# Four attention layers on one core: the small stages of the multi-head layers written in one go, with the third block in score bank 2

## What was changed

Each rider's three blocks are written in one step: blocks 0 and 1 in banks 0 and 1 as before, block 2 in bank 2 behind a wait for the second exponential of the step in progress. ScalarE copies the first two behind the first exponential of the rider's step and the third behind the second. Scores of banks 0 and 1 wait for the first copy, those of banks 2 and 3 for the second. The projection moves from step 9 to 8, the middle item from 12 to 11, and the invert, widen, normalise, residual and the GpSimd parts of the items are put a step earlier in their engines' programs. At the very end of the stage the three blocks of the last riders also go in one go.

```diff
-    DEN_STEP, WIDEN_STEP, Y_STEP, TR_STEP = 2, 6, 9, 14
-    ITEM_STEPS = (4, 12, 16)
+    DEN_STEP, WIDEN_STEP, Y_STEP, TR_STEP = 2, 6, 8, 14
+    ITEM_STEPS = (4, 11, 16)
...
-    def rider(n, kt):
-
-        if n >= 0 and rider_from(n, kt):
-            return rider_from(n, kt), 0
-        if n >= 0 and kt and rider_from(n, kt - 1) and rider_from(n, kt - 1)[0] != "rows":
-            return rider_from(n, kt - 1), 1
...
-                    if kt == DEN_STEP + 2 and n:
+                    item = item_at(n, kt)
+                    if kt == DEN_STEP + 1 and n:
                         widen(n - 1)
-                    if kt == WIDEN_STEP + 1 and n:
+                    if kt == WIDEN_STEP and n:
                         normalise(n - 1)
...
-                    item = item_at(n, kt - 1)
...
             def take_part(user, part):
...
                 else:
-                    take(user, slice(2 * P, 3 * P), S[:, 0, RIDE:RIDE + P])
+                    take(user, slice(2 * P, 3 * P), S[:, 2, RIDE:RIDE + P])
...
                     for hp in range(2):
                         exp_tile(n, kt, hp)
-                        if hp == 0 and rider(n, kt):
-                            take_part(*rider(n, kt))
+                        if rider(n, kt):
+                            take_part(rider(n, kt), hp)
...
-                    if kt == DEN_STEP + 2 and n:
+                    if kt == DEN_STEP + 1 and n:
                         invert(n - 1)
...
-            def banks_left(n, kt):
+            def banks_left(n, kt, hp):
...
                 if rider(n, kt):
-                    pe.wait_ge(*left(*rider(n, kt)))
+                    pe.wait_ge(*left(rider(n, kt), hp))

             def scores(n, kt, hp):
...
-                if hp == 0:
-                    banks_left(n, kt - 1)
+                banks_left(n, kt - 1, hp)
...
-            def ride_ahead(n, kt):
-
-                if rider(n, kt):
-                    pe.wait_ge(exp_done, n * TILES + 2 * kt - 1)
-                    banks_left(n, kt - 1)
-                    ride(*rider(n, kt))
+            def ride_ahead(n, kt):
+
+                user = rider(n, kt)
+                if not user:
+                    return
+                pe.wait_ge(exp_done, n * TILES + 2 * kt - 1)
+                banks_left(n, kt - 1, 0)
+                if user[0] == "rows":
+                    rows_of(user[1])
+                    return
+                for t in range(2):
+                    block_of(user, t, S[:, t, RIDE:RIDE + P])
+                pe.wait_ge(exp_done, n * TILES + 2 * kt)
+                banks_left(n, kt - 1, 1)
+                block_of(user, 2, S[:, 2, RIDE:RIDE + P])
```

More of the change, by code:

```diff
@@ L101, in item_at, with rider @@
                 return (r + 1, *ITEMS[i])
-    def rider_from(n, kt):
+    def rider(n, kt):
         if kt == DEN_STEP and n:
@@ L115, in multi_head_layers @@
     RIDERS = [("item", (0, *i)) for i in ITEMS] + [("rows", 0)]
-    RIDERS += [rider_from(n, kt) for n in range(N) for kt in range(T) if rider_from(n, kt)]
+    RIDERS += [rider(n, kt) for n in range(N) for kt in range(T) if rider(n, kt)]
     RIDERS += [("den", N - 1), ("wide", N - 1), ("y", N - 1)]
@@ L440, in _ @@
                             normalised(first[0], first[2] + 1)
-                    if kt == DEN_STEP + 2 and n:
+                    item = item_at(n, kt)
+                    if kt == DEN_STEP + 1 and n:
                         widen(n - 1)
-                    if kt == WIDEN_STEP + 1 and n:
+                    if kt == WIDEN_STEP and n:
                         normalise(n - 1)
-                    if kt == Y_STEP + 1 and rider_from(n, Y_STEP) == ("y", n - 1):
+                    if rider(n, kt) == ("y", n - 1):
                         residual(n - 1)
@@ L453, in _ @@
                         values(item[0], item[2])
-                    if kt == ITEM_STEPS[0] + 1 and item and item[1] == "X" and NORMED[item[0] // NB]:
+                    if kt == ITEM_STEPS[0] and item and item[1] == "X" and NORMED[item[0] // NB]:
                         normalised(item[0], item[2] + 2)
@@ L483, in take_rows, with take_den @@
                 nc.scalar.copy(neg_rows[:], S[0:NPART * COMBOS, 0, RIDE:RIDE + P]).then_inc(rider_left, 1)
-            def take_den(m, blocks):
+            def take_den(m, blocks, of):
                 if m:
@@ L489, in take_den @@
                 nc.scalar.copy(den_sb[:, blocks.start * HG:blocks.stop * HG].rearrange("p (t j) -> p t j", j=HG),
-                               S[:, 0:blocks.stop - blocks.start, RIDE:RIDE + P].rearrange("p t (j r) -> p t j r", r=HCOL)
-                               [:, :, :, DH]).then_inc(rider_left, 1)
+                               of.rearrange("p t (j r) -> p t j r", r=HCOL)[:, :, :, DH]).then_inc(rider_left, 1)
             def take(user, ride, of):
@@ L515, in take_part @@
                 if user[0] == "rows":
-                    take_rows(user[1])
+                    if part == 0:
+                        take_rows(user[1])
                 elif user[0] == "den":
-                    take_den(user[1], slice(2, 3) if part else slice(0, 2))
+                    blocks = slice(2, 3) if part else slice(0, 2)
+                    take_den(user[1], blocks, S[:, blocks, RIDE:RIDE + P])
                 elif part == 0:
@@ L538, in _ @@
             copy_out(N - 1)
-            for i in range(6):
+            for i, kind in enumerate(("den", "wide", "y")):
                 act.wait_ge(last_ready, i + 1)
-                take_part((("den", "wide", "y")[i // 2], N - 1), i % 2)
+                for part in range(2):
+                    take_part((kind, N - 1), part)
         @block.vector
@@ L731, in weighted @@
                 mm.then_inc(pv_done, 1)
[L733 to L739, removed]
-                for t in range(2):
-                    mm = block_of(user, t, S[:, t, RIDE:RIDE + P])
-                return mm
-            def ride_ahead(n, kt):
-                if rider(n, kt):
-                    pe.wait_ge(exp_done, n * TILES + 2 * kt - 1)
-                    banks_left(n, kt - 1)
-                    ride(*rider(n, kt))
+            def ride_ahead(n, kt):
[7 more added lines that the diff above has]
+                    return
+                for t in range(2):
+                    block_of(user, t, S[:, t, RIDE:RIDE + P])
+                pe.wait_ge(exp_done, n * TILES + 2 * kt)
+                banks_left(n, kt - 1, 1)
+                block_of(user, 2, S[:, 2, RIDE:RIDE + P])
             def rows_of(m):
@@ L823, in _ @@
             pe.wait_ge(exp_done, N * TILES)
[L824 to L828, removed]
+            for i, kind in enumerate(("den", "wide", "y")):
+                if i:
+                    pe.wait_ge(*left((("den", "wide")[i - 1], N - 1)))
+                else:
+                    pe.wait_ge(o_copied, N)
+                for t in range(QT):
+                    mm = block_of((kind, N - 1), t, S[:, t, RIDE:RIDE + P])
+                mm.then_inc(last_ready, 1)
 def single_head_layers(nc, X, ident, ins, L, NB):
```

## The computation

```python
# layer 0; layer 1 is the same behind a layer norm over the channels
qkv = xf @ Wqkv + bqkv                              # xf: [4, 2304, 128]
q, k, v = split(qkv, 3)                             # 8 heads of 16
attn = softmax(einsum('bqhd,bkhd->bhqk', q, k) / sqrt(16))
out = einsum('bhqk,bkhd->bqhd', attn, v).reshape(b, L, 128) @ Wo + bo
x = xf + out
# layers 2 and 3: group norm, then one head of 128 channels, residual
```

## The kernel as it stood

| what | value |
|---|---|
| time, median of 3 runs (lowest to highest) | 5101.62 us (5100.43 to 5101.71) |
| profiled execution: time, span | 5103.61 us, 5101.9 us |
| granted TensorE clock, mean over the span | 0.987 |
| busy, share of the span: TensorE (matmul) | 4862.5 us, 95% |
| VectorE | 3967.4 us, 78% |
| ScalarE | 3499.9 us, 69% |
| GpSimd | 733.6 us, 14% |
| 100 to 3700 us (multi-head): TensorE, VectorE, ScalarE busy | 3461.85, 3172.74, 2890.09 us |
| VectorE idle ahead of the maxima of two banks (L555), all steps | 343.6 us, of which 328.4 for TensorE's `M` |
| ScalarE idle ahead of the exponentials (L470) | 594.4 us, of which 564.2 for TensorE's `S` |

### Its profile

How to read it: one execution, slowest core, us unless ns; L and a number is a source line. 1 busy time by engine, 2 the same in 40 slices (tenths; PEclk the granted TensorE clock), 3 DMA queues, 4 the chain that set the end, 5 groups by cost and what they waited for, 6 DMA issues and landing times. The chain is left out here.

```text
span 5101.9 us, 93250 instructions
## 1 busy us (share of the span) xinstructions
PE 4862.5 (95%) x36192; PEld 2002.9 (39%) x36192; DVE 3967.4 (78%) x5506; ACT 3499.9 (69%) x5402; POOL 733.6 (14%) x1256
## 2 busy tenths in 40 slices
PE   4999999999999999999999999998799999999998
PEld 2233233333323323332332333322466666666665
DVE  3988988998998898899889889995455555555554
ACT  1888888888888888888888888887344444444443
POOL 3011012111111111211111111001211011001000
PEclk7999999999999999999999999999899999999999
DMA  3001001000100100010010010000000000000001
GB/s 70 2 8 22 2 2 22 9 1 14 17 1 2 28 3 1 15 15 1 8 22 2 1 23 8 2 2 3 5 1 1 1 1 1 1 1 1 1 1 38
DMA packets 49176, 45.79 MB, mean 9 GB/s; under 512 B 13410, under 2 KB 43364, under 8 KB 48740
## 3 DMA queue, kind: packets, MB, share of 16 engines
q1 hardware_dynamic: 48740, 39.83, 4.6%
HBM read 6.17 MB, written 4.72 MB: 2 GB/s over the span
## 5 line engine op out<-in xcount | busy, mean ns | idle before, releaser
L470 ACT ACTIVATE probs<-S 128x768 f32<-128x768 f32 x3456 | 2708.4, 813 | 594.4 <-PE S L719 564.2
L555 DVE TENSOR_REDUCE max_part<-M 128x2 f32<-128x1024 f32 (+1 forms) x1728 | 2111.7, 1222 | 343.6 <-PE M L674 328.4
L729 PE MATMUL O<-probs,v 128*32 128x384 f32 x13824 | 1475.4, 499 | 0.6 <-ACT probs L470 0.5
L674 PE MATMUL M<-ks,qs 48*128 48x512 f16 (+1 forms) x5760 | 1339.4, 364 | 46.4 <-DVE max_part L555 26.9
L566 DVE TENSOR_REDUCE max_part<-M 128x1 f32<-128x512 f32 (+1 forms) x1728 | 1171.6, 678 | 0.0
L719 PE MATMUL S<-qs,ks 50*128 50x384 f16 x6912 | 931.6, 325 | 17.5 <-ACT probs L470 4.1
L1133 DVE TENSOR_REDUCE mxp<-S 128x2 f32<-128x1024 f32 (+1 forms) x432 | 400.4, 955 | 444.2 <-PE S L1295 433.9
L1314 PE MATMUL O<-prT,va 128*128 128x384 f32 x1728 | 685.7, 487 | 0.0
L674 PEld LDWEIGHTS M<-ks,qs 48*128 48x128 f16 x5760 | 346.3, 93 | 819.1 <-DVE max_part L555 493.5
L1087 ACT COPY prT<-Tb 128x384 f32<-128x384 f32 x432 | 206.3, 478 | 604.3 <-PE Tb L1303 604.0
L719 PEld LDWEIGHTS S<-qs,ks 50*128 50x128 f16 x6912 | 345.9, 94 | 421.9 <-ACT probs L470 355.8
(11 more groups left out here) (130 smaller groups left out, 2295.6 us busy)
## 6 DMA issues: line engine op xcount, KB each, us to landing
ks<-k_part SPq DMA_DIRECT2D x192, 72.0 KB, 2.6
qs<-q_part SPq DMA_DIRECT2D x192, 72.0 KB, 2.8
qs<-neg_rows SPq DMA_DIRECT2D x384, 1.5 KB
out_dram<-X SPq DMA_DIRECT2D x4, 1152.0 KB, 10.2
wqkv<-in_L_conv_Wqkv_dram SPq DMA_DIRECT2D x1, 192.0 KB
wqkv<-in_L_conv_w_qkv_dram SPq DMA_DIRECT2D x1, 192.0 KB
wo<-in_L_conv_Wo_dram SPq DMA_DIRECT2D x8, 8.0 KB
wo<-in_L_conv_w_out_dram SPq DMA_DIRECT2D x8, 8.0 KB
```

Source lines behind the costliest of these rows:

```text
L470: nc.scalar.activation(probs[:, kt % 2, 2 * hp:2 * hp + 2, :], S[:, 2 * hp:2 * hp + 2, 0:QC], ACT.Exp, scale=UNLIFT).then_inc(exp_done, 1)
L555: nc.vector.tensor_reduce(out, of, axis=AX.X, op=ALU.max).then_inc(a_done, 1)
L674: yield nc.tensor.matmul(M[:, bank, w * keys:(w + 1) * keys], qs[rows, r % 2, g, qc, pair, t * P:(t + 1) * P], ks[rows, r % 2, 2 * g + pai ...
L729: mm = nc.tensor.matmul(O[j * HCOL:(j + 1) * HCOL, 0:QC], v[:, r % 2, kt, g * HG + j, :], probs[:, kt % 2, j, :], start=(kt == 0), stop=(k ...
```

## Timing with the edit

Run time went up by 2.4%.

| what | before | after |
|---|---|---|
| time, median of four runs (lowest to highest) | 5101.15 us (5100.43 to 5101.71) | 5225.55 us (5223.15 to 5225.63) |
| ratio, 95% interval | | 1.0242 [1.0230, 1.0254] |
| profiled execution: time, span | 5103.61, 5101.9 us | 5223.15, 5221.3 us |
| granted TensorE clock, mean | 0.987 | 0.988 |
| TensorE idle ahead of the `S` scores' matmuls | 17.5 us | 177.3 us |

The account below looks back on a forecast made before the run. TensorE and VectorE were taken as nearly balanced in the multi-head stage. Terms 42 + 21 + 24 + 10 = 97 us, three quarters taken: 5102 + 73 = 5175 us, range 5060 to 5235; slower by over 0.2% at 0.67.

Parts of the forecast that it names:

- the scores behind a K or Q stage: Next scores of banks 2 and 3, needing both ScalarE copies gone: TensorE stands some 0.7 us.
- the other stages: Small stages other than K, Q and denominators, with shorter copies: the scores' wait behind them put at 0.2 to 0.4 us.
- the free steps between small stages: Steps without a small stage let ScalarE catch up, so three quarters of 97 us, 73 us, is taken.
- the sum of 97 us: Net estimate over all small stages: 42 (K, Q) + 21 (X, V) + 24 (widenings) + 10 (projections), denominators near zero.
- the denominators' stages: 96 small stages for denominators: wait behind them near 0.1 us, net cost near zero.
- the widenings +0.25 us each: 96 widening stages at +0.25 us net each, 24 us in the sum.
- K and Q stages: 84 small stages at +0.5 us net each, 42 us in the sum.
- V stages +0.25: V stages, counted with X as 84 at +0.25 us net each, 21 us together.
- the gain in front: Removed wait of the third block for ScalarE's copy of the first two blocks, about 0.25 us.
- X stages: X stages, counted with V as 84 at +0.25 us net each, 21 us together.
- projections +0.2: 48 projection stages at +0.2 us net each, 10 us in the sum.
- The strongest way to the other side: Steps between absorb the second copy's wait; the removed 0.25 us counts about half at 408 small stages; ends near 5050 us.

## Review

### Why the kernel became slower, and where the prediction held and missed

The change writes a small stage's three blocks in one step, the third in score bank 2, and the kernel went from 5101.15 to 5225.55 us, +124.4. The main cause is that TensorE, which runs its matmuls in program order, now meets two waits for ScalarE that it did not have before:

1. The scores of banks 2 and 3 in the step behind a small stage wait for ScalarE's copy of the third block out of bank 2, and that copy stands at the end of a chain of exponential, copy, exponential, copy. This wait is the larger one. TensorE's idle time ahead of the scores rose from 17.5 to 177.3 us, 161.7 of it ended by such copies. With the third copies left out (all but those of the denominators) the kernel took 5129.97 us, 95.6 less. With the first copies left out too it took 5055.25 us: all these copies cost 170.3 us here. In the kernel before they cost 98.4 us (from 5101.50 us, its median in later runs, to 5003.10 without them). Net, +71.9 us.
2. The third block waits inside the ride for the second exponential of the step in progress, 0.32 us at a denominators' stage in the trace. With that wait taken away as well, in the kernel without copies, 57.5 us went (5055.25 to 4997.74).

What the change was able to give, three blocks without a break, is the rest: 4997.74 against 5003.10 us, -5.4, little more than the 4.4 us between the lowest and the highest run of the latter. The three add up to 124.0 us because they are the differences along one chain of kernels; that the sum closes proves nothing. The two waits do overlap in part. For the exponential, TensorE's weight loads for the widenings stood 69.1 us in the changed kernel, 82.9 without the copies, and 59.4 without the wait as well; for the denominators 89.6, 89.6 and 59.4. So about 40 us of the second wait stand in the changed kernel itself, and with the waits taken away in the other order the split would be nearer 90 and 40 (estimate from these rows; no run shows it). The wait for the copies is the larger either way. Moving the steps back alone changed 2.7 us.

The Trainium skill, PSUM — Partial Sum Buffer, section "PSUM bank collisions raise a hardware error", asks that PSUM be guarded by bank and quadrant and not by address; by that rule scores for columns 0 to 383 have to wait for a copy out of columns 384 to 511 of their bank. The kernel waits in this way, and the trace shows what it costs (0.71 us at a K stage); no run here let the two overlap.

The prediction, 5175 us with 5060 to 5235 as its range and "slower" as the likeliest outcome, held in direction, and the time lies near the upper end of the range, 50 us above the value forecast. Point by point:

- That the scores behind a K or Q stage would stand some 0.7 us for the second copy: right. The 84 of them waited 59.8 us in the trace, 0.71 us each. Most of the wait lies elsewhere, though: the other stages, put at 0.2 to 0.4 us, waited 0.42 us each (185 widenings, projections and V stages, 77.3 us), and the transposes (X) 0.71 us where their copy is scaled like K's (24) and 0.42 us where it is plain (18). The denominators, put near 0.1 us, waited 0.4 us in all.
- That the free steps between small stages would let ScalarE catch up and give back a quarter (the sum of 97 us cut to 73): wrong. ScalarE does catch up, as the step behind each long one lasts 1.74 us again, like a step with no stage at all, but the time that TensorE stood is not returned. This cut is the term that took the forecast furthest from its own sum.
- That the denominators' stages would cost near zero, and the widenings +0.25 us each: wrong. Groups of 18 steps with only these two and the rows of maxima went from 32.83 to 33.61 us (from one VectorE maximum to the one 18 steps on, 15 groups); from the step distances, about +0.35 and +0.46 us each, 0.10 of the 0.35 at the two steps where VectorE's reciprocal was put a step earlier. 0.78 us over 96 groups is some 75 us where 24 were forecast. The wait of the third block for the exponential was not in the sum at all; it shows where two short transposes do not fill the time until the exponential ends (0.32 us at the denominators), and not at the K stage read.
- That K and Q stages would cost +0.5 us net and V stages +0.25: measured +0.23 for each, by difference ((1.46 - 0.78) / 3, as groups with three such stages grew by 1.46 us). For K and Q the wait was right and the gain in front was too small: the ride lengthens its step by 0.83 to 0.87 us, where the two parts and their tail had cost 1.25 to 1.48, so 0.4 to 0.6 us is saved and not 0.25.
- That X stages would cost +0.25 and projections +0.2: measured +0.36 and about +0.17, by difference in the same way.
- The strongest way to the other side, some 5050 us if the steps in between absorbed the wait: they did not, although the saving in front is there for K and Q, and larger than it assumed.

So the terms of the denominators and widenings were too low (24 us against some 75) and that of K and Q too high (42 against some 19), and then came a cut with no row behind it. The sum of 97 us was nearer to the 124 measured than the 73 forecast, in part by luck, since these two errors have opposite signs. Not tried: the third block in a bank that no scores need.

### What to carry to other kernels

When a small job borrows columns of a buffer that the main loop recycles, its price is set by when the buffer is given back, at the end of the reader's queue, and not by the job's own work; here some 160 us of new waits stood at matmuls that the change did not touch. Before merging parts of such a job, write down for every bank which instruction gives it back last and how long after the main loop wants it, and look for a new wait inside the job as well as behind it. Here TensorE and VectorE were nearly balanced, and slack that ScalarE got in the following steps gave none of the lost time back.

### What the runs showed of the hardware

ScalarE's rows overlap: an exponential of 0.81 us begun at 2069.68 is followed by a copy that starts at 2070.39, 0.10 us before it ends, so a chain of the two is shorter than the sum of its rows. An engine that waits starts a little after the end of the row it waited for: the second K copy ended at 2072.00 (2071.53 + 0.47) and the scores that waited for it started at 2072.14, 0.14 us later.
